# A product with gamma moved from VectorE to GpSimd: the last norm of the experts in a four-stage transformer kernel

## The chip, the core and the metric

The kernel runs on one core of one Trainium2 chip. The metric is device time in microseconds, the median of the runs. The engines go by their short names: PE (TensorE; PEld is its weight load), DVE (VectorE), ACT (ScalarE), POOL (GpSimd), and SP, which here only starts transfers. Each engine works through its own list of instructions in order, and semaphores order the engines among each other.

## The reference

Input x has 32 sequences of 256 tokens, 128 wide, in float32. Four layers follow each other, each added to its input after a plain layer norm:

```
x = x + attn_a(layernorm(x))   # 16 heads, full attention within a sequence
x = x + ffn(layernorm(x))      # 8 experts, the best 2 of them, then a norm
x = x + attn_b(layernorm(x))   # 8 heads in windows, then a norm and an MLP
x = x + ffn(layernorm(x))      # the same experts again
```

The change is at the end of `ffn`:

```
logits = x @ Wg + bg;  topk_w = softmax(top2(logits))
mixed  = sum over the two chosen experts of topk_w * (relu(x @ W1 + b1) @ W2 + b2)
y = mixed + x
return gamma * (y - mean(y)) * rsqrt(var(y) + 1e-5) + beta
```

## The kernel before

*Tiles and passes.* The 8192 tokens are cut into 16 tiles of 512, held as 128 partitions by 4 blocks by 128. The stages of a tile are called A, F1, B and F2. They run as a software pipeline: one pass has stage A of one tile, F1 of the one before it, and B and F2 of older ones. Stage B is cut in two, so that a pass has the end of B for one tile and the start of B for the next. There are ten kinds of pass; the full one is written once ahead of a loop and then run 11 times by the loop (`Fori`), and the others fill and drain the pipeline. In 13 passes A, the end of B and the end of F2 stand together.

*Lanes and the planner.* The work of a pass is three lists of steps, called lanes: A, B, and the experts' lane (`ffn_lane`), which runs F1's eight experts and then F2's. `lay_out` makes from them one order for each engine. It simulates the pass: `WORK` says which engines a step uses, one after the other, and for how long; `builds_on` says what it needs. Whenever an engine comes free, the step that can start first is taken, with a small preference for A, then B, then the experts. Within one lane the steps of an engine keep the lane's order. `ends` holds when a step is done for those that build on it; for a norm it is the end of its first entry, as the entry on POOL prepares something else. The order that comes out is fixed: `every_pass` writes each engine's instructions in it, and the waits are on counting semaphores (`sig`).

*The end of an experts' stage.* PE sums the experts in `acc`. On DVE `total` adds the stage's normalized input (`sum`, line 1143); `stats` (lines 991 to 1001) makes mean and variance; on POOL `stats` makes `rstd` by a power of -1/2 (line 793); on DVE `norm` with n = 1 scales four blocks (line 1009) and multiplies all of them with gamma (line 1017); `ffn_out` (line 1027) adds `resid`, which is the stage's input plus beta, made early on POOL (`norm` with n = 0, line 788). For F1 the sum is x2, the input of stage B: B's `stats`, `norm`, PE's `turn` (a transpose), `lo` and the projections follow. For F2 it is the output, which SP stores.

These steps are placed in the lane by `TRAIL`: while the other stage's experts start, after expert 0's beginning `stats` with n = 1, and ahead of expert 1's steps `norm` with n = 1 and `ffn_out`:

```
TRAIL = {0: (("stats", 1),), 1: (("norm", 1), ("ffn_out",))}
```

Since the lane runs one expert ahead (`AHEAD = 1`), the steps `hidden` and `gate` of the other stage's expert 1 (two each, c = 0 and 1) stand in the lane ahead of this `norm`, those of expert 2 behind it. `gate` is POOL's main work: a product of a hidden tile with the rows of its gates (line 821), which PE's `expert_out` (line 1371) takes. B's second norm uses the same lines 1009 and 1017 on DVE, and line 1020 for its beta.

*Around it.* SP loads the next x_in once A's `attn_out` has read the last one (line 1085), and A's `stats` of the next tile follows on DVE in the same pass.

Of the kernel before, what the change touches and what calls it, by code (L numbers as in the profile page):

```python
# [18 lines left out]
DIM = 128  # L19
# [105 lines left out]
for _f in (F1, F2):  # L125
    WORK.update({
        ("stats", _f): (("DVE", 1.6), ("Pool", 1.0)), ("norm", _f): (("DVE", 1.5), ("Pool", 1.27)),
        ("norm", _f, 1): (("DVE", 2.4),), ("turn", _f): (("PE", 0.42), ("ACT", 0.6)), ("lo", _f): (("DVE", 0.69),),
        ("logits", _f): (("PE", 1.2), ("DVE", 1.35)), ("route", _f): (("ACT", 0.2), ("DVE", 1.2)),
        ("gates", _f): (("PE", 0.12), ("DVE", 0.3)), ("mix", _f): (("PE", 0.95),),  # L130
        ("hidden", _f): (("PE", 0.75), ("ACT", 0.69)), ("gate", _f): (("Pool", 1.27),),
        ("expert_out", _f): (("PE", 0.95),), ("total", _f): (("DVE", 0.75),), ("ffn_out", _f): (("DVE", 0.69),)})
# [187 lines left out]
def lay_out(lanes, last=None):  # L320
# [46 lines left out]
    while left:  # L367
        best = None
        for engine in ENGINES:
            for n, queue in enumerate(queues[engine]):  # L370
                if not queue:
                    continue
                step, at, length = queue[0]
                since, slot = ready(engine, step, at)
                if since is None:
                    continue
                rank = (max(since + LATENCY, free[engine]), since + PATIENCE[n], n)
                if best is None or rank < best[:3]:
                    best = (*rank, engine, slot)
        t, _, n, engine, slot = best  # L380
        step, at, length = queues[engine][n].pop(0)
        left -= 1
        if engine == "PE":
            t += SWITCH * (mode(step) != array)
            array = mode(step)
        free[engine] = t + length
        op_ends[step, at] = t + length
        ops = work_of(step)
        if at == len(ops) - 1 or (step[0] == "norm" and at == 0):
            ends.setdefault(step, t + length)  # L390
        if slot is not None:
            key = key_of(step)
            slots[key], before[key] = slot, (holder.get((user_of(step), slot), (None, True)),)
            holder[user_of(step), slot] = (key, False)
        taken[engine].append((step, n))
# [67 lines left out]
    return 3 if name == "ffn_out" or name in ("stats", "norm") and args[0] == 1 else 2  # L463


VEC_STEPS = {A: 13, B: 22, F1: 37, F2: 37}


class Place:
# [30 lines left out]
def hybrid_kernel(nc, x, split_raw, wave_phase, wave_amp, direct_w, bias_rows, consts, out):  # L500
# [3 lines left out]
    with ExitStack() as ctx:  # L504
# [162 lines left out]
        for s in (F1, F2):  # L667
            signals(
                s, vec_step=VEC_STEPS[s], var_ready=2, rstd_ready=2, tok_ready=1, turned=1, hi_ready=1, lo_ready=1,
                logit_mm=1, logits_ready=1, gap_ready=1, gap_exped=1, gates_ready=1, gates_turned=1, gates_copied=1,  # L670
                gates_stored=16 * J, resid_ready=1, x_ready=1, totalled=1,
                hid_mm=EXPERTS * FC, hid_ready=EXPERTS * FC, hid_gated=EXPERTS * FC, out_mm=EXPERTS * FC,
                **{f"rows_loaded{i}": 16 * EXPERTS // GATE_SLOTS for i in range(GATE_SLOTS)})

# [106 lines left out]
        @block.gpsimd  # L781
        def _(pool):
            nc.gpsimd.memset(neg_half[:, :], -0.5).then_inc(neg_half_ready.sem, 1)
            pool.wait_ge(rest_loaded.sem, REST)
            pool.wait_ge(neg_half_ready.sem, 1)

            def add(s, dst, a, b):
                nc.gpsimd.tensor_tensor(dst[:, :, :], a[:, :, :], b, ALU.add).then_inc(sig[s, "resid_ready"].sem, 1)

            def stats(t, s, n):  # L790

                pool.wait_ge(sig[s, "var_ready"].sem, sig[s, "var_ready"].at(t, n + 1))
                nc.gpsimd.tensor_tensor(lane_of[s].rstd[:, :], lane_of[s].var[:, :], neg_half[:, :],  # L793
                                        ALU.pow).then_inc(sig[s, "rstd_ready"].sem, 1)

            def norm(t, s, n):
                if s in (F1, F2) and n == 0:

                    pool.wait_ge(sig[s, "tok_ready"].sem, sig[s, "tok_ready"].at(t, 1))
                    if s == F2:  # L800
                        pool.wait_ge(x_out_free.sem, x_out_free.at(t, 16))
                    add(s, lane_of[s].resid, x_from[s], over_blocks(d_col("beta_f", DIM)))
                elif s == B and n == 0:

                    pool.wait_ge(sig[B, "tok_ready"].sem, sig[B, "tok_ready"].at(t, 1))
                    add(s, lane_of[B].resid, lane_of[B].y, over_blocks(d_col("bo", DIM)))
                    add(s, resid2, x2, over_blocks(d_col("b2b", DIM)))
                elif s == B:

                    pool.wait_ge(sig[B, "tok_ready"].sem, sig[B, "tok_ready"].at(t, 2))  # L810
                    pool.wait_ge(sig[B, "resid_ready"].sem, sig[B, "resid_ready"].at(t, 2))
                    add(s, resid2, resid2, mid[:, :, :])

            def gate(t, s, e, c):

                slot = hid[:, (FC * e + c) % HID_SLOTS, :]
                if c == 0:
                    rows = sig[s, f"rows_loaded{e % GATE_SLOTS}"]
                    pool.wait_ge(rows.sem, rows.at(t, 16 * (e // GATE_SLOTS + 1)))
                pool.wait_ge(sig[s, "hid_ready"].sem, sig[s, "hid_ready"].at(t, FC * e + c + 1))  # L820
                nc.gpsimd.tensor_tensor(slot, slot, gate_rows[:, e % GATE_SLOTS, :],  # L821
                                        ALU.mult).then_inc(sig[s, "hid_gated"].sem, 1)

            every_pass(pool, "Pool", {"stats": stats, "norm": norm, "gate": gate})


# [84 lines left out]
        def _(vec):  # L911
# [92 lines left out]
            def norm(t, s, n):  # L1004
# [6 lines left out]
                if n == 0:  # L1011
                    last.then_inc(sig[s, "tok_ready"].sem, 1)
                    return
                own(s, last)
                settle(t, s)
                gamma, beta = ("gamma_b", "beta_b") if s == B else ("gamma_f", "beta_f")
                own(s, v.tensor_tensor(g.z[:, :, :], g.z[:, :, :], over_blocks(d_col(gamma, DIM)), ALU.mult))
                settle(t, s)
                if s == B:
                    v.tensor_tensor(mid[:, :, :], g.z[:, :, :], over_blocks(d_col(beta, DIM)),  # L1020
                                    ALU.add).then_inc(sig[s, "tok_ready"].sem, 1)

            def ffn_out(t, s):

                vec.wait_ge(sig[s, "resid_ready"].sem, sig[s, "resid_ready"].at(t, 1))
                g = lane_of[s]
                v.tensor_tensor(x_to[s][:, :, :], g.z[:, :, :], g.resid[:, :, :],
                                ALU.add).then_inc(sig[s, "x_ready"].sem, 1)
# [442 lines left out]
```

## Time and profile before

| what | value |
|---|---|
| median of 3 runs | 2373.62 us (2373.41 to 2375.15) |
| the profiled execution's own time | 2373.22 us |
| its span, first to last instruction | 2371.4 us |
| mean granted clock of PE | 0.954 of full speed |
| PE busy | 2090.9 us, 88% |
| DVE busy | 1443.0 us, 61% |
| ACT busy | 1100.6 us, 46% |
| POOL busy | 874.5 us, 37% |

The profile is one execution. Times in its rows are in microseconds from the start of the span. A busy share is a mean over stages that differ; which engine sets the time of a stage is read from the timeline of that stage and from who waits there.

### The profile page before, as it was taken

To read this page: it belongs to the slowest core of one execution; us is meant where nothing else is said; L and a number is where in the kernel's file an instruction comes from. 1 tells how busy PE (TensorE), PEld (TensorE's weight loads), DVE (VectorE), ACT (ScalarE), POOL (GpSimd) and SP (SyncE) were. 2 spreads that over 40 slices of the span, in tenths; PEclk is the share of its full clock that TensorE was granted. 3 is DMA by queue.
4 is the path that set the end of the run, shared out by engine and by line. 5 is a ranking of instruction groups with operands and counts; after the bars stand their busy time and mean duration, and the time that the engine had idled before them with its cause. 6 is when DMAs were issued, how large, how long until landed. Compare 5 with 4: busy or idle time off the path is not lost.

```text
span 2371.4 us, 47178 instructions
## 1 busy us (share of the span) xinstructions
PE 2090.9 (88%) x17952; PEld 1696.0 (72%) x17952; DVE 1443.0 (61%) x3558; ACT 1100.6 (46%) x1447; POOL 874.5 (37%) x709
## 2 busy tenths in 40 slices
PE   1677999999899898999989899898989999999876
PEld 1455777777777777777777677777767777777765
DVE  5446666667566565756656576675657656665441
ACT  2333645536354453635445364454535445453332
POOL 0031334344343433434343343444433343433523
PEclk9888999999999998999999999999999999999987
DMA  2010111101101110101110110111110111110101
GB/s 107 1 41 5 37 41 41 41 28 41 33 23 41 42 41 25 40 19 41 41 42 32 33 35 25 42 41 34 36 37 19 41 42 41 40 33 29 54 5 41
DMA packets 57512, 85.15 MB, mean 36 GB/s; under 512 B 5986, under 2 KB 24034, under 8 KB 57060
## 3 DMA queue, kind: packets, MB, share of 16 engines
q1 hardware_dynamic: 57316, 82.14, 11.1%
q8 instruction: 172, 2.82, 0.5%
q14 instruction: 24, 0.20, 0.0%
HBM read 77.40 MB, written 4.72 MB: 35 GB/s over the span
## 4 chain that ended last, share of the span: by engine, by line
PE 65%; DVE 20%; issue 9%; DMA 3%; ACT 2%; POOL 1%; SPq 0%; DVEq 0%; POOLq 0%; ACTq 0%
PE acc L1371 16%; PE one L1160 16%; PE bank L1251 9%; PE bank L1160 6%; PE one L1166 6%; PE one L1290 4%; PE bank L1256 3%; PE one L1329 2%; DMA x_in<-x_dram 2%; DVE B_sum L1009 2%; DVE q_st_A L1046 1%; DVE shift_A L1056 1%; PE bank L1223 1%; DVE F_stats L991 1%; PE acc L1363 1%
## 5 line engine op out<-in xcount | busy, mean ns | idle before, releaser
L821 POOL TENSOR_TENSOR scratch<-scratch,gate_rows 128x512 f32<-128x512 f32 x512 | 661.3, 1300 | 932.3 <-ACT scratch L903 721.3
L1371 PE MATMUL acc<-direct,scratch 128*128 128x128 f32 x4096 | 571.4, 284 | 5.0 <-POOL scratch L821 5.0
L1371 PEld LDWEIGHTS acc<-direct,scratch 128*128 128x128 f32 x4096 | 530.2, 195 | 58.4 <-POOL scratch L821 7.6
L903 ACT ACTIVATE scratch<-one,direct 128x512 f32<-128x512 f32 x512 | 351.4, 687 | 470.4 <-PE one L1160 467.6
L874 ACT ACTIVATE scratch<-bank 128x1024 f32<-128x1024 f32 (+1 forms) x384 | 348.5, 919 | 242.6 <-PE bank L1251 131.0
L1056 DVE TENSOR_REDUCE shift_A<-bank 128x4 f32<-128x1024 f32 x256 | 310.1, 1222 | 132.1 <-PE bank L1251 131.9
L1160 PE MATMUL one<-F_hi,w_hi 128*128 128x512 f32 x512 | 249.0, 486 | 5.7 <-DVE q_st_B L1062 5.7
L857 ACT ACTIVATE signed_hi<-bank,const 128x1024 fp32r<-128x1024 f32 (+1 forms) x176 | 185.2, 1070 | 146.1 <-PE bank L1223 81.7
L1160 PE MATMUL one<-F_lo,w_hi 128*128 128x512 f32 x512 | 207.7, 406 | 0.0
L1160 PE MATMUL one<-F_hi,w_lo 128*128 128x512 f32 x512 | 207.6, 405 | 0.0
L1256 PE MATMUL bank<-mask_bf,pick_bf 64*128 64x160 bf16 x2048 | 151.7, 241 | 0.0
L793 POOL TENSOR_TENSOR F_rstd<-F_var,neg_half 128x4 f32<-128x4 f32 x64 | 65.1, 1016 | 230.3 <-DVE F_var L1001 230.3
L1056 DVE TENSOR_REDUCE shift_B<-bank 128x4 f32<-128x640 f32 x128 | 103.0, 822 | 76.6 <-PE bank L1256 76.6
L1251 PE MATMUL bank<-k_st_A,q_st_A 32*128 32x256 f32 x1024 | 124.3, 337 | 13.1 <-DVE shift_A L1056 9.6
L1290 PE MATMUL one<-scratch,values_A 128*32 128x256 f32 x2048 | 132.7, 396 | 0.3 <-ACT scratch L874 0.3
L1160 PEld LDWEIGHTS one<-F_hi,w_hi 128*128 128x128 f32 x512 | 101.9, 199 | 32.1 <-DVE q_st_B L1062 9.9
L1251 PEld LDWEIGHTS bank<-k_st_A,q_st_A 32*128 32x128 f32 x1024 | 73.8, 189 | 69.4 <-issue 33.6
L1251 PE MATMUL bank<-k_st_B,q_st_B 64*128 64x160 f32 x512 | 81.2, 341 | 42.2 <-DVE k_st_B L1046 40.8
L1160 PEld LDWEIGHTS one<-F_lo,w_hi 128*128 128x128 f32 x512 | 99.6, 195 | 24.3
L1251 PE MATMUL bank<-q_st_A,k_st_A 32*128 32x256 f32 x1024 | 109.8, 308 | 5.8 <-DVE q_st_A L1062 4.1
L1160 PEld LDWEIGHTS one<-F_hi,w_lo 128*128 128x128 f32 x512 | 101.2, 198 | 3.4
L793 POOL TENSOR_TENSOR A_rstd<-A_var,neg_half 128x4 f32<-128x4 f32 x16 | 16.3, 1017 | 225.3 <-DVE A_var L1001 225.3
(176 smaller groups left out, 3599.3 us busy)
## 6 DMA issues: line engine op xcount, KB each, us to landing
gate_rows<-gates_far_F SPq DMA_DIRECT2D x256, 256.0 KB, 3.4
x_in<-x_dram SPq DMA_DIRECT2D x16, 256.0 KB, 3.3
out<-F_resid SPq DMA_DIRECT2D x16, 256.0 KB, 2.4
scratch<-split_raw_dram SPq DMA_DIRECT2D x1, 2180.0 KB, 10.2
gates_far_F<-gates_t SPq DMA_DIRECT2D x128, 4.0 KB
direct<-direct_dram SPq DMA_DIRECT2D x1, 1946.0 KB
scratch<-wave_phase_dram SPq DMA_DIRECT2D x1, 640.0 KB, 4.2
scratch<-wave_amp_dram SPq DMA_DIRECT2D x1, 640.0 KB, 5.1
```

The lines of the kernel that those rows point to most:

```text
L793: nc.gpsimd.tensor_tensor(lane_of[s].rstd[:, :], lane_of[s].var[:, :], neg_half[:, :], ALU.pow).then_inc(sig[s, "rstd_ready"].sem, 1)
L821: nc.gpsimd.tensor_tensor(slot, slot, gate_rows[:, e % GATE_SLOTS, :], ALU.mult).then_inc(sig[s, "hid_gated"].sem, 1)
L857: nc.scalar.activation(signed(t, s, n), proj_bank(t, s, n), ACT.Identity, scale=c_col("s_" + kind), **kw).then_inc(sig[s, "proj_hi"].sem, 1)
L874: nc.scalar.activation(probs_of[s][:, at:at + 2, 0:n], bank[:, t.slots["score", s, q, g], :, 0:n], ACT.Exp, scale=float(DH[s]) ** -0.5).th ...
L903: nc.scalar.activation(hid[:, n % HID_SLOTS, :], one_bank(t, "hidden", s, e, c), ACT.Relu, bias=d_col("b1", at=n)).then_inc(sig[s, "hid_re ...
L1056: v.tensor_reduce(dst[:, at:at + 2, :, 3 * DH[s]], src, AX_X, ALU.max, negate=True).then_inc(sig[s, "max_taken"].sem, 1)
L1160: last = mm(dst, a if tokens is None else b, b if tokens is None else a, start=(i == 0), stop=close and i == 2)
L1166: last = nc.tensor.transpose(dst[:, block_tokens(j)], src(j), ident)
L1251: last = mm(room[:, i, cols], stay[rows, c, block_tokens(2 * seq + blk)], move[rows, c, window(s, seq, blk)], start=True, stop=(s == A))
L1256: last = mm(room[:, i, cols], pick_bf[rows, half, :], mask_bf[rows, half, blk, :], start=False, stop=(half == 1))
L1290: last = mm(ot[VCOL * i:VCOL * (i + 1), window(s, seq, blk)], v_of[s][:, 2 * seq + blk, first:first + VCOL], probs_of[s][:, at, blk * SPAN ...
L1371: last = mm(by_block(acc[:, :])[:, j, :], hid[:, n % HID_SLOTS, block_tokens(j)], d_col("w2", DIM, n * DIM), start=False, stop=(n == FC * ...
```

## The change

The product with gamma of the experts' last norm (F1 and F2; not B's norm) goes from DVE to POOL. DVE signals `z_ready` after the four scalings, POOL multiplies in place and signals `scaled`, and `ffn_out` on DVE waits for that as well. The planner's costs follow: the norm is now 1.5 on DVE and then 1.27 on POOL, in place of 2.4 on DVE, and it counts as done when POOL's part is done. DVE's own steps with a `vec_step` count go from 37 to 35 a stage. As the costs change, the planner lays out all engines' orders anew.

```diff
-        ("norm", _f, 1): (("DVE", 2.4),), ("turn", _f): (("PE", 0.42), ("ACT", 0.6)), ...
+        ("norm", _f, 1): (("DVE", 1.5), ("Pool", 1.27)), ("turn", _f): (("PE", 0.42), ("ACT", 0.6)), ...
...
-        if at == len(ops) - 1 or (step[0] == "norm" and at == 0):
+        if at == len(ops) - 1 or (step[0] == "norm" and at == 0 and step[1:] not in ((F1, 1), (F2, 1))):
             ends.setdefault(step, t + length)
...
-VEC_STEPS = {A: 13, B: 22, F1: 37, F2: 37}
+VEC_STEPS = {A: 13, B: 22, F1: 35, F2: 35}
...
+                elif s in (F1, F2):
+
+                    pool.wait_ge(sig[s, "z_ready"].sem, sig[s, "z_ready"].at(t, 1))
+                    z = lane_of[s].z
+                    nc.gpsimd.tensor_tensor(z[:, :, :], z[:, :, :], over_blocks(d_col("gamma_f", DIM)),
+                                            ALU.mult).then_inc(sig[s, "scaled"].sem, 1)
...
+                if s != B:
+                    last.then_inc(sig[s, "z_ready"].sem, 1)
+                    return
                 own(s, last)
                 settle(t, s)
-                gamma, beta = ("gamma_b", "beta_b") if s == B else ("gamma_f", "beta_f")
-                own(s, v.tensor_tensor(g.z[:, :, :], g.z[:, :, :], over_blocks(d_col(gamma, DIM)), ALU.mult))
+                own(s, v.tensor_tensor(g.z[:, :, :], g.z[:, :, :], over_blocks(d_col("gamma_b", DIM)), ALU.mult))
...
             def ffn_out(t, s):
 
                 vec.wait_ge(sig[s, "resid_ready"].sem, sig[s, "resid_ready"].at(t, 1))
+                vec.wait_ge(sig[s, "scaled"].sem, sig[s, "scaled"].at(t, 1))
```

## Rows read from the trace of the kernel before

**Rows 1.** The page's first part: busy us, share of the span, instructions.
```profile
PE 2090.9 (88%) x17952; PEld 1696.0 (72%) x17952; DVE 1443.0 (61%) x3558; ACT 1100.6 (46%) x1447; POOL 874.5 (37%) x709
```
**Rows 2.** Windows: stretch, length, busy by engine, PEclk, DMA share, GB/s.
```profile
1072.00:1214.00 142.00, 131.75 (x1122) 107.78 (x1122) 86.62 (x220) 67.94 (x90) 54.03 (x45) 0.94 0.11 34
...
1071.00:1081.00 10.00, 5.47 (x25) 5.50 (x26) 4.58 (x19) 0.60 (x1) 2.49 (x3) 0.65 0.14 42
...
1171.00:1181.00 10.00, 7.40 (x62) 6.22 (x62) 7.40 (x21) 0.71 (x2) 3.56 (x4) 0.66 0.01 2
```
**Rows 3.** Groups of instructions, whole span, POOL line 788: busy us, mean ns.
```profile
L788 POOL TENSOR_TENSOR x<-x,direct 128x512 f32<-128x512 f32 x32 | 40.9, 1277 | 2.5 <-DVE F_y L1009 2.5
```
**Rows 4.** The tile F_sum: duration ns min/median/max, first and last start.
```profile
L1017 DVE TENSOR_TENSOR F_sum<-F_sum,direct x32: 691/693/1799, 191.2 to 2367.2; 128x512 f32<-128x512 f32 x32
L1027 DVE TENSOR_TENSOR x<-F_sum,x x16: 682/692/1649, 194.7 to 2241.1; 128x512 f32<-128x512 f32 x16
L1027 DVE TENSOR_TENSOR F_resid<-F_sum,F_resid x16: 684/1590/1606, 399.0 to 2368.0; 128x512 f32<-128x512 f32 x16
```
**Rows 5.** Timeline of DVE, F2's end: start us, us, instruction, [idle before].
```profile
1082.79 0.69 DVE L1017 TENSOR_TENSOR F_sum<-F_sum,direct 128x512 f32<-128x512 f32 x1
1086.72 1.94 DVE L1046 SCALAR_TENSOR_TENSOR reson<-bank,const,signed_hi 128x1024 fp32r<-128x1024 f32 x2 [3.24 <-ACT signed_hi L857]
1088.59 2.45 DVE L1009 TENSOR_SCALAR B_sum<-B_sum,B_mean,B_rstd 128x128 f32<-128x128 f32 x4
1091.07 0.69 DVE L1017 TENSOR_TENSOR B_sum<-B_sum,direct 128x512 f32<-128x512 f32 x1
...
1095.39 1.59 DVE L1027 TENSOR_TENSOR F_resid<-F_sum,F_resid 128x512 f32<-128x512 f32 x1
```
**Rows 6.** Timeline of DVE in the same pass, F1's end and B.
```profile
1147.05 0.69 DVE L1017 TENSOR_TENSOR F_sum<-F_sum,direct 128x512 f32<-128x512 f32 x1
1147.77 0.69 DVE L1027 TENSOR_TENSOR x<-F_sum,x 128x512 f32<-128x512 f32 x1
...
1151.74 1.12 DVE L1009 TENSOR_SCALAR B_y<-x,B_mean,B_rstd 128x128 f32<-128x128 f32 x4 [1.12 <-POOL B_rstd L793]
...
1209.84 0.69 DVE L1034 TENSOR_TENSOR B_lo<-one,B_hi 128x512 fp32r<-128x512 f32 x1 [1.95 <-ACT B_hi L844]
```
**Rows 7.** Timeline of POOL: the same pass, and the tail.
```profile
1087.92 2.78 POOL L821 TENSOR_TENSOR scratch<-scratch,gate_rows 128x512 f32<-128x512 f32 x2 [2.33 <-ACT scratch L903]
1092.65 1.28 POOL L788 TENSOR_TENSOR x<-x,B_sum 128x512 f32<-128x512 f32 x1 [1.96 <-DVE B_sum L1020]
...
1148.69 1.28 POOL L821 TENSOR_TENSOR scratch<-scratch,gate_rows 128x512 f32<-128x512 f32 x1 [2.53 <-ACT scratch L903]
...
2365.04 1.02 POOL L793 TENSOR_TENSOR F_rstd<-F_var,neg_half 128x4 f32<-128x4 f32 x1 [3.75 <-DVE F_var L1001]
```
**Rows 8.** Timeline of PE in the same pass.
```profile
1098.23 0.50 PE L1160 MATMUL bank<-B_hi,w_hi 128*128 128x512 f32 x1 [0.39 <-DVE q_st_A L1046]
...
1153.44 0.60 PE L1166 MATMUL one<-const,B_y 128*128 128x128 f32 x4
...
1173.60 0.50 PE L1251 MATMUL bank<-k_st_B,q_st_B 64*128 64x160 f32 x2 [3.30 <-DVE k_st_B L1046]
```
**Rows 9.** The chain that ended last: start us, us, what.
```profile
1213.93 3.66 issue
...
2300.88 1.12 DVE B_sum L1009 x4
```
**Rows 10.** Timeline of DVE in the tail.
```profile
2364.80 0.17 DVE L1001 SCALAR_TENSOR_TENSOR F_var<-F_m,F_quart 128x4 f32<-128x4 f32 x1
2366.10 1.12 DVE L1009 TENSOR_SCALAR F_sum<-F_sum,F_mean,F_rstd 128x128 f32<-128x128 f32 x4 [1.13 <-POOL F_rstd L793]
2367.25 0.69 DVE L1017 TENSOR_TENSOR F_sum<-F_sum,direct 128x512 f32<-128x512 f32 x1
2367.98 0.69 DVE L1027 TENSOR_TENSOR F_resid<-F_sum,F_resid 128x512 f32<-128x512 f32 x1
```

More of the change, by code:

```diff
@@ L127 @@
         ("stats", _f): (("DVE", 1.6), ("Pool", 1.0)), ("norm", _f): (("DVE", 1.5), ("Pool", 1.27)),
-        ("norm", _f, 1): (("DVE", 2.4),), ("turn", _f): (("PE", 0.42), ("ACT", 0.6)), ("lo", _f): (("DVE", 0.69),),
+        ("norm", _f, 1): (("DVE", 1.5), ("Pool", 1.27)), ("turn", _f): (("PE", 0.42), ("ACT", 0.6)), ("lo", _f): (("DVE", 0.69),),
         ("logits", _f): (("PE", 1.2), ("DVE", 1.35)), ("route", _f): (("ACT", 0.2), ("DVE", 1.2)),
@@ L670, in hybrid_kernel @@
                 logit_mm=1, logits_ready=1, gap_ready=1, gap_exped=1, gates_ready=1, gates_turned=1, gates_copied=1,
-                gates_stored=16 * J, resid_ready=1, x_ready=1, totalled=1,
+                gates_stored=16 * J, resid_ready=1, x_ready=1, totalled=1, z_ready=1, scaled=1,
                 hid_mm=EXPERTS * FC, hid_ready=EXPERTS * FC, hid_gated=EXPERTS * FC, out_mm=EXPERTS * FC,
@@ L1013, in norm @@
                     return
+                if s != B:
+                    last.then_inc(sig[s, "z_ready"].sem, 1)
+                    return
                 own(s, last)
                 settle(t, s)
-                gamma, beta = ("gamma_b", "beta_b") if s == B else ("gamma_f", "beta_f")
-                own(s, v.tensor_tensor(g.z[:, :, :], g.z[:, :, :], over_blocks(d_col(gamma, DIM)), ALU.mult))
+                own(s, v.tensor_tensor(g.z[:, :, :], g.z[:, :, :], over_blocks(d_col("gamma_b", DIM)), ALU.mult))
                 settle(t, s)
-                if s == B:
-                    v.tensor_tensor(mid[:, :, :], g.z[:, :, :], over_blocks(d_col(beta, DIM)),
-                                    ALU.add).then_inc(sig[s, "tok_ready"].sem, 1)
+                v.tensor_tensor(mid[:, :, :], g.z[:, :, :], over_blocks(d_col("beta_b", DIM)),
+                                ALU.add).then_inc(sig[s, "tok_ready"].sem, 1)
             def ffn_out(t, s):
                 vec.wait_ge(sig[s, "resid_ready"].sem, sig[s, "resid_ready"].at(t, 1))
+                vec.wait_ge(sig[s, "scaled"].sem, sig[s, "scaled"].at(t, 1))
                 g = lane_of[s]
```

## The prediction

> **What bounds the kernel now.** I read the page's first part, then busy time by stretches, then the group rows of the lines that the diff touches, then the timelines of DVE, POOL and PE where these lines run in one steady pass, and last the chain that ended last. The first part says that PE is the bound of the whole: busy 88% of the span, DVE 61%, POOL 37% [rows 1]. One steady pass, from the end of one experts' lane to the same point a pass later, takes about 142 us, of which PE is busy 131.75, DVE 86.62 and POOL 54.03 [rows 2]. So about 10 us of a pass are PE's to win, and two holes make most of it: the pass boundary, where the chain has 3.66 us of "issue" [rows 9], and the place where PE stands 3.30 us for k_st_B [rows 8], which DVE makes late because A's statistics, queued ahead of it, wait until x_in has landed. Over the 10 us with each hole the granted clock is 0.65 and 0.66 [rows 2], so after them PE runs partly at the lower of its two levels, 1.2 GHz. Neither hole is made by the product with gamma. What an edit to DVE and POOL can change is which of DVE's results reach PE late.
>
> **What the change removes.** The 32 products on DVE: 693 ns each in the median [rows 4], two a pass, so 1.4 us of DVE's 86.62 a pass and 32 x 0.693 = 22 us in all. What that is worth is read where they stand.
>
> F2's product starts at 1082.79 and takes 0.69; DVE is then idle 3.24 us, since the next instruction in its queue, A's first stack, waits for ACT's signed_hi [rows 5]. Taking the product out makes that idle time 3.9 us, and no later instruction starts sooner. The cover is that wait alone; if it were gone the product would be worth 0.69 us a pass.
>
> F1's product runs at 1147.05, ahead of the sum that makes B's input at 1147.77 [rows 6]. PE works through that time without a hole, so here it is B's start that counts, and that gets later, not earlier (below). The two `vec_step` waits that go with each product on DVE cost some 0.03 us each by the gap in the tail (2366.10 + 1.12 = 2367.22 to 2367.25 [rows 10]), and stand in the same covered places.
>
> **What it adds on POOL.** 32 instructions of the form of the beta sum: 128x512 float32, one operand a row broadcast over the blocks, which took 1277 ns [rows 3]. That is 32 x 1.28 = 41 us more on POOL's 874.5 [rows 1]; POOL is no bound by its sum. What it does lies in two things: the queue it stands in, and what it does to DVE.
>
> *The queue.* On every engine a lane's steps run in the lane's order. In the experts' lane the norm of step 1 comes behind both gates of the other lane's expert 1. On DVE nothing of that lane's lies between, but on POOL the new product stands behind gate (1,1). For F1 this gate ran at 1148.69, after 2.53 us of waiting for ACT, and ended at 1149.97 [rows 7]; the product then ends near 1149.97 + 1.28 + 0.05 = 1151.3, where before the sum itself started at 1147.77. B's input is thus 3.5 us later in each pass, and B's first norm would start at 1155.2 and not at 1151.74 [rows 6]. Behind the waiting sum on DVE stand B's statistics, norm and `lo`, and on PE B's turn. That turn now starts at 1153.44 [rows 8], 0.6 us after B's norm ended (1151.74 + 1.12). With PE's order as it is PE would stand 3.5 - 0.6 = 2.9 us in each of the 15 passes that have A beside it. But PE's order is made anew: the planner is told of the POOL step and that only its end frees the sum, so it can put the second experts' hidden and expert_out steps ahead of B's turn. There is also room at the other end: B's last `lo` ends at 1209.84 + 0.69 = 1210.5, and after the pass the chain has 3.66 us of "issue" from 1213.93 to 1217.6 before PE can use it [rows 6, 9], 7 us in all. So I count B's delay as covered: 0. The bounds are 0 and 2.9 x 15 = 43 us.
>
> *F2's product and DVE.* It stands behind F1's gate (1,1) and ahead of gate (2,0). Those two ran as one stretch from 1087.92 to 1090.70, and POOL was then free until 1092.65 [rows 7]. The product goes between them and pushes gate (2,0) to about 1090.7 to 1092.0. At that time DVE has no slack: from 1086.72 to 1097.0, the end of F2's sum, none of its instructions has idle time before it, and at 1098.23 PE waits 0.39 us for a q_st_A [rows 5, 8]. Beside the two gates B's four norm instructions took 2.45 us; the same four took 1.12 us in the tail of the run, with POOL idle [rows 5, 9]: one POOL stretch cost DVE 1.3. F2's last sum tells the same for an instruction with two operands in SBUF: 1590 ns in the median, beside gates, against 692 for F1's, which stood clear of most of them [rows 4]. With gate (2,0) moved to 1090.7 it meets B's product with gamma at 1091.07, of that form and at 0.69 now [rows 5]. The price of one such meeting is between 0 (it falls into a gap) and 1.3; I take 1.59 - 0.69 = 0.9, since it is an instruction of the same form that is met. It falls in the 13 passes that have A's start, B's end and F2's end together: 13 x 0.9 = 11.7 us, bounds 0 and 13 x 1.3 = 17.
>
> By the Trainium skill (SBUF — State Buffer, section Who interferes with whom) a DVE instruction with two SBUF inputs contends with a GpSimd instruction that reads SBUF, and the one that comes second blocks for the whole of the first. By that rule alone a full instruction of 1.28 us would be lost at each meeting, an estimate of 13 x 1.28 = 16.6 us, and the time 2390.5; the rows, where the wait is a part of one, give 11.7. The same skill (Perfetto Trace Analysis, section Optimizing Scalar/DVE Operations) says that moving work between these two engines "might not help".
>
> *The tail.* After the last expert nothing covers the norm: DVE norm 2366.10 + 1.12, product, sum at 2367.98 [rows 10]. By the rstd before it the hop to POOL is 0.07 (2364.80 + 0.17 to 2365.04) and the hop back 0.04 (2365.04 + 1.02 to 2366.10) [rows 7, 10]. New: 0.07 + 1.28 + 0.04 = 1.39 from the norm's end to the sum, in place of 0.76: +0.6 us, sure.
>
> *The sum.* The profiled execution took 2373.2, 0.4 below the median of 2373.6. 2373.2 + 0.6 + 11.7 + 0 = 2385.5.
>
> **The rivals.**
> 1. All of it is hidden: the new order moves POOL's product or B's norm so that they don't meet. The loss is the tail's 0.6: 2374. For it: POOL is busy only 54 of 142 us [rows 2]. Against it: POOL's order within the lane is fixed, and so is the meeting with B's norm as long as the two lanes keep step.
> 2. The planner's costs don't cover B's delay: PE stands for B's turn, 2.9 us x 15 on top of the tail: 2417. For it: PE had only 0.6 us to spare there. Against it: the planner sees the delay, and PE has experts' work to put in.
> 3. Faster, by the wait for x_in. PE stands 3.30 us because B's last stacks are queued on DVE behind A's statistics [rows 8]. If B runs 3.5 us later against A, the statistics may come while PE still has projections of B that need nothing from DVE. It decides at 3.3 us: so much work of PE's must stand between A's attn_out and the first instruction that needs what is queued behind the statistics, more than now. Fully won it is 3.3 x 13 = 43 us (2331), half won 2352. Against it: B's earlier stacks then stand behind the same wait, and the third projection needs the room that the first stack frees.
> 4. Faster, because DVE's 1.4 us a pass were on the path: 13 x 1.4 = 18, 2355. For it: DVE has no idle time from 1086.72 to 1097. Against it: F2's product lies ahead of a 3.24 us gap, and F1's under PE's work.
>
> **How the numbers follow.** Chances: the forecast 0.38 (its own range 2379 to 2392, from half a meeting a pass to the full price), rival 1 0.20, rival 2 0.12, rival 3 0.18, rival 4 0.12. A measurement of this kernel can tell about 0.2%, 4.7 us, from no change. Rivals 3 and 4 are faster: 0.30; rival 1 is the same: 0.20; the forecast and rival 2 are slower: 0.50. The range runs from 2350, where rival 4 and half of rival 3 are in, to 2412, where most of rival 2 is left out: 2 in 10 outside.
>
> **What the profile of the changed kernel would show.** POOL has 32 more 128x512 products of about 1.28 us, and DVE's group of 32 is gone; both are sure. F2: the 3.24 us gap ahead of A's first stack stays; B's norm and its product with gamma take more than the 2.45 + 0.69 us of now, by 0.9. F1: the product stands behind gate (1,1), B's first norm comes some 3.5 us later against the end of F1's experts, and PE's turn for B is put later without a wait for B_y. PE's hole ahead of B's maxima, or ahead of a projection of B, stays near 3.3 us. The tail is 0.6 us longer. I am wrong if the pass gets shorter: then the order made anew did more than the moved instruction, and the hole at x_in is where I would look first; or if B's norm and product keep their times, as then POOL's extra work meets nothing.

## The result: slower by 3.9%, and the profile after

The changed kernel takes 2466.91 us, median of 4 runs (2458.05 to 2474.75), against 2374.39 for the kernel before (4 runs): a ratio of 1.0387 with an interval of 1.0349 to 1.0426, or 92 us. That is outside the predicted range of 2350 to 2412. The profiled execution took 2470.35, its span is 2468.5.

The page's first part of the changed kernel:

```profile
PE 2178.9 (88%) x17952; PEld 1753.0 (71%) x17952; DVE 1450.1 (59%) x3526; ACT 1102.4 (45%) x1447; POOL 904.5 (37%) x741
```

Beside [rows 1]: POOL has 32 more instructions and DVE 32 fewer, as the change says. The row to stop at is PE's. It has the same 17952 matmuls, and they are busy 88.0 us longer (2178.9 - 2090.9), while the span is 97.1 longer. So most of the loss isn't PE waiting but PE running the same work more slowly: the mean granted clock (the share of TensorE's full 2.4 GHz that the chip lets it have) went from 0.954 to 0.923.

One steady pass of the changed kernel by windows, and 10 us in it (columns as in [rows 2]):

```profile
1257.00:1407.00 150.00, 137.95 (x1122) 111.43 (x1122) 89.96 (x220) 68.05 (x90) 56.78 (x47) 0.91 0.10 33
...
1317.00:1327.00 10.00, 8.80 (x72) 5.67 (x72) 5.97 (x20) 3.94 (x6) 0.00 (x0) 0.69 0.00 1
```

The pass is some 8 us longer than the 142 of [rows 2], for the same 1122 matmuls, at a clock of 0.91 in place of 0.94. The second row is a dip of the clock that the pass of before doesn't have at this place: there the 20 us up to F2's gates ran at 1.00 (next section).

F2's end on DVE, beside [rows 5], and POOL at the same time, beside [rows 7]:

```profile
1271.11 1.94 DVE L1054 SCALAR_TENSOR_TENSOR reson<-bank,const,signed_hi 128x1024 fp32r<-128x1024 f32 x2 [3.98 <-ACT signed_hi L863]
1272.97 3.46 DVE L1015 TENSOR_SCALAR B_sum<-B_sum,B_mean,B_rstd 128x128 f32<-128x128 f32 x4
1276.46 0.69 DVE L1025 TENSOR_TENSOR B_sum<-B_sum,direct 128x512 f32<-128x512 f32 x1
...
1280.78 1.60 DVE L1035 TENSOR_TENSOR F_resid<-F_sum,F_resid 128x512 f32<-128x512 f32 x1
```

```profile
1272.31 1.29 POOL L827 TENSOR_TENSOR scratch<-scratch,gate_rows 128x512 f32<-128x512 f32 x1 [2.66 <-ACT scratch L909]
1273.56 1.27 POOL L807 TENSOR_TENSOR F_sum<-F_sum,direct 128x512 f32<-128x512 f32 x1
1274.81 1.28 POOL L827 TENSOR_TENSOR scratch<-scratch,gate_rows 128x512 f32<-128x512 f32 x1
```

The product lies between the two gates, as predicted. DVE's wait ahead of A's first stack is 3.98 us, the 3.24 of before and the 0.69 of the product. B's four norm instructions take 3.46 in place of 2.45: 1.0 us more. B's product with gamma, which I had taken for the one that is hit, kept its 0.69, since POOL was done at 1276.09, ahead of it.

F1's end on POOL and DVE, beside [rows 7] and [rows 6], and PE's turn of B with the next hole, beside [rows 8]:

```profile
1339.56 1.27 POOL L827 TENSOR_TENSOR scratch<-scratch,gate_rows 128x512 f32<-128x512 f32 x1 [2.53 <-ACT scratch L909]
1340.79 1.29 POOL L807 TENSOR_TENSOR F_sum<-F_sum,direct 128x512 f32<-128x512 f32 x1
```

```profile
1342.18 0.69 DVE L1035 TENSOR_TENSOR x<-F_sum,x 128x512 f32<-128x512 f32 x1 [3.81 <-POOL F_sum L807]
...
1346.70 2.07 DVE L1015 TENSOR_SCALAR B_y<-x,B_mean,B_rstd 128x128 f32<-128x128 f32 x4 [0.62 <-POOL B_rstd L793]
...
1405.69 0.69 DVE L1042 TENSOR_TENSOR B_lo<-one,B_hi 128x512 fp32r<-128x512 f32 x1 [1.95 <-ACT B_hi L850]
1406.64 0.69 DVE L1151 TENSOR_TENSOR F_sum<-acc,F_y 128x512 f32<-128x512 f32 x1 [0.26 <-PE acc L1379]
```

```profile
1348.90 0.65 PE L1174 MATMUL one<-const,B_y 128*128 128x128 f32 x4 [0.45 <-DVE B_y L1015]
...
1360.97 0.79 PE L1168 MATMUL bank<-B_hi,w_hi 128*128 128x512 f32 x1 [2.70 <-DVE q_st_B L1054]
```

The sum of F1 waits 3.81 us for POOL, since the product stands behind the gate. Yet PE waits for B's norm only 0.45, and the hole at x_in has moved from k_st_B's scores to a projection, 2.70 in place of 3.30. B's last `lo` now ends just 0.26 us ahead of what the next total waits for.

The tail, beside [rows 10]:

```profile
2462.54 1.12 DVE L1015 TENSOR_SCALAR F_sum<-F_sum,F_mean,F_rstd 128x128 f32<-128x128 f32 x4 [1.13 <-POOL F_rstd L793]
2465.10 0.69 DVE L1035 TENSOR_TENSOR F_resid<-F_sum,F_resid 128x512 f32<-128x512 f32 x1 [1.45 <-POOL F_sum L807]
```

From the norm's end (2463.66) to the sum it is 1.44 us in place of 0.76, 0.7 more. All that can be seen of the moved product has the size foretold; none of it makes 92 us.

*Where in the pass it is lost.* To find the place I took the start of DVE's total of F2 as zero of each steady pass (8 or 9 passes of a run) and averaged when DVE starts its landmarks after it. "gelu_out" is the sum at the end of stage B's MLP, "gates" the copy of F2's gates after the router.

| us from F2's total | F2 sum | gelu_out | F2 gates | F1 total | F1 sum | B's norm | last B lo | pass |
|---|---|---|---|---|---|---|---|---|
| before | 23.20 | 41.98 | 62.37 | 67.03 | 75.54 | 79.50 | 136.32 | 140.45 |
| after | 23.95 | 41.80 | 68.94 | 74.08 | 85.95 | 90.49 | 147.31 | 148.26 |

F1's total is 7.05 us later, and 6.75 of that comes between gelu_out and F2's gates: 27.1 us in place of 20.4. Nothing of the moved products stands there: F2's has ended some 24 us earlier, F1's comes some 15 us later. The pass as a whole is 7.8 us longer, and 12 full passes of that make 94.

### The profile page after: what moved, and what is told of

Same layout as the page of the kernel before. It is cut to its first block, busy times and chain, and to the rows that moved or that the text cites. A ratio compares the mean times of both kernels' runs of the same rounds, so it can differ in the third digit from the quotient of the medians.

```text
span 2468.5 us, 47101 instructions
## 1 busy us (share of the span) xinstructions
PE 2178.9 (88%) x17952; PEld 1753.0 (71%) x17952; DVE 1450.1 (59%) x3526; ACT 1102.4 (45%) x1447; POOL 904.5 (37%) x741
## 4 chain that ended last, share of the span: by engine, by line
PE 58%; DVE 18%; issue 10%; POOL 5%; DMA 5%; ACT 2%; SPq 1%; POOLq 0%; DVEq 0%; ACTq 0%
PE one L1168 13%; PE acc L1379 12%; PE bank L1259 7%; PE bank L1168 7%; PE one L1174 5%; PE one L1298 5%; POOL scratch L827 3%; PE bank L1264 3%; DVE shift_A L1064 3%; PE one L1337 2%; DVE B_sum L1015 2%; DMA x_in<-x_dram 2%; DMA gate_rows<-gates_far_F 2%; DVE q_st_A L1054 1%; PE bank L1231 1%
## 5 line engine op out<-in xcount | busy, mean ns | idle before, releaser
L827 POOL TENSOR_TENSOR scratch<-scratch,gate_rows 128x512 f32<-128x512 f32 x512 | 653.0, 1284 | 1103.6 <-ACT scratch L909 815.2
L1379 PEld LDWEIGHTS acc<-direct,scratch 128*128 128x128 f32 x4096 | 535.7, 195 | 64.4 <-POOL scratch L827 11.5
L1379 PE MATMUL acc<-direct,scratch 128*128 128x128 f32 x4096 | 565.0, 282 | 6.0 <-POOL scratch L827 6.0
L1168 PE MATMUL one<-F_hi,w_hi 128*128 128x512 f32 x512 | 254.4, 497 | 0.0
L1264 PE MATMUL bank<-mask_bf,pick_bf 64*128 64x160 bf16 x2048 | 160.4, 250 | 0.0
L1298 PE MATMUL one<-scratch,values_A 128*32 128x256 f32 x2048 | 148.1, 432 | 0.3 <-ACT scratch L880 0.3
L1168 PE MATMUL bank<-B_hi,w_hi 128*128 128x512 f32 x192 | 89.2, 465 | 42.6 <-DVE q_st_B L1054 35.5
L888 ACT ACTIVATE ot_sb<-one 128x512 f32<-128x512 f32 x64 | 38.3, 598 | 162.5 <-PE one L1298 162.5
L1298 PEld LDWEIGHTS one<-scratch,values_A 128*32 128x32 f32 x2048 | 64.4, 122 | 58.4 <-issue 29.6
```

The source lines that it names most:

```text
L1168: last = mm(dst, a if tokens is None else b, b if tokens is None else a, start=(i == 0), stop=close and i == 2)
L1264: last = mm(room[:, i, cols], pick_bf[rows, half, :], mask_bf[rows, half, blk, :], start=False, stop=(half == 1))
L1298: last = mm(ot[VCOL * i:VCOL * (i + 1), window(s, seq, blk)], v_of[s][:, 2 * seq + blk, first:first + VCOL], probs_of[s][:, at, blk * SPAN ...
L1379: last = mm(by_block(acc[:, :])[:, j, :], hid[:, n % HID_SLOTS, block_tokens(j)], d_col("w2", DIM, n * DIM), start=False, stop=(n == FC * ...
```

## The experiments

The question was what the longer stretch comes from: the moved instruction (its queue on POOL and the meeting with DVE), or the orders of all engines, which the planner made anew from the changed costs. In the kernels with the old order, all engines keep the order of before, and the moved product is put into POOL's queue by hand. Ratios are against runs of the kernel before on the same chip, with the interval behind.

**1. Both products on POOL, old order, behind the gate.** So it is in the full passes; in those that fill and drain the pipeline the product stands ahead of the gates.

```diff
-        ("norm", _f, 1): (("DVE", 1.5), ("Pool", 1.27)), ...
+        ("norm", _f, 1): (("DVE", 2.4),), ...
...
+AHEAD_OF_GATES = {0: (("stats", 1), ("norm", 1)), 1: (("ffn_out",),)}
...
-                for name, *args in TRAIL.get(e, ()):
+                for name, *args in (TRAIL if "next A" in running and "F2 end" in running else AHEAD_OF_GATES).get(e, ()):
...
+            if engine == "Pool":
+                for on in range(upto, len(lanes[n])):
+                    if any(e == "Pool" for e, _ in work_of(lanes[n][on])):
+                        break
+                    if lanes[n][on] in (("norm", F1, 1), ("norm", F2, 1)):
+                        order += lanes[n][upto:on + 1]
+                        upto = on + 1
+                        break
```

> All engines keep the order of the kernel before; only the product with gamma stands on POOL, behind gate (1,1) in the full passes (12 of them) and right behind rstd in the others. Theory Q (the place in POOL's queue and the meeting on DVE make the loss): F1's sum comes 3.5 us later, PE stands 2.9 us for B's turn, B's norm at F2's end takes 3.4 us in place of 2.4: 12 x (2.9 + 1.0) = 47 us on 2374, about 2421. Theory O (the order that the planner makes anew is the loss): the moved instruction costs little, about 2374 to 2390.

Measured 2429.74 us, 1.0228 (1.0202 to 1.0253). So without any new order there is a loss too, but of another make: the pass is 144.60 us, F2's gates come at 63.36, nearly as before, and the sum of F1 at 80.08, 4.5 us late. Here PE does wait. Its timeline at F1's end:

```profile
1172.66 0.50 PE L1177 MATMUL one<-F_hi,w_hi 128*128 128x512 f32 x1 [1.17 <-DVE A_y L1095]
...
1176.51 0.66 PE L1183 MATMUL one<-const,B_y 128*128 128x128 f32 x4 [1.55 <-DVE B_y L1024]
```

A_y stands behind the waiting sum in DVE's queue, B_y needs the sum; together 2.7 us a pass, near the 2.9 of rival 2. The waits of PE over the whole run (us, times, longest) bear it out; the kernel before has a single wait for that B_y, of 4.4 us, and none for this A_y:

```profile
PE one L1183 <- DVE B_y L1024: 20.4, 13, 1.8
PE one L1177 <- DVE A_y L1095: 14.0, 12, 1.2
```

**2. The same with the product ahead of the gates.**

```diff
-TRAIL = {0: (("stats", 1),), 1: (("norm", 1), ("ffn_out",))}
+TRAIL = {0: (("stats", 1), ("norm", 1)), 1: (("ffn_out",),)}
...
```

> As the run above, but the product stands on POOL right behind rstd, ahead of gates (1,0) and (1,1), in every pass. Theory Q: F1's sum is 0.7 us later (1.28 + 0.1 in place of 0.69), of which PE has 0.6 to spare, F2's product runs in DVE's idle time ahead of A's first stack and meets nothing: 2374 to 2380. Theory O: the same, 2374 to 2380. If it were the work on POOL itself, wherever it stands, about 2400 or more.

Measured 2387.83, 1.0043 (1.0029 to 1.0057). The steady pass is 140.65 us against 140.45, and every landmark lies within 0.5 us of before: with the gate out of its way the moved product costs the steady pass nothing. The 0.4% that is left (which misses the expected 2374 to 2380) lies in the passes that fill and drain the pipeline; what makes it there wasn't followed up. Experiments 1 and 5 have the product ahead of the gates in those passes too, so a part of their loss can be of this kind.

**3. The new orders, and the product stays on DVE.** The kernel before, with the changed kernel's costs for the planner.

```diff
-        ("norm", _f, 1): (("DVE", 2.4),), ...
+        ("norm", _f, 1): (("DVE", 1.5), ("Pool", 1.27)), ...
...
-        if at == len(ops) - 1 or (step[0] == "norm" and at == 0):
+        if at == len(ops) - 1 or (step[0] == "norm" and at == 0 and step[1:] not in ((F1, 1), (F2, 1))):
```

> The order that the planner makes for the change, on all engines, but the product stays on DVE as before. Theory Q: the waits at F1's sum (3.8 us of DVE) and the meeting at B's norm (1.0 us) go, the rest of the order is harmless: 2374 to 2400. Theory O: the stretch ahead of F1's total stays 4.9 us longer and B's turn stays where the new order has put it: 2374 + 12 x 4.9 = 2433 or more, up to 2455.

Measured 2437.74, 1.026 (1.0229 to 1.029). Nothing is moved, and two thirds of the loss are there. F2's gates come at 67.60, as late as in the changed kernel. The stretch shows it by windows and in PE's next block of A's values:

```profile
1297.00:1301.00 4.00, 3.45 (x20) 2.11 (x24) 3.83 (x12) 1.09 (x2) 0.00 (x0) 0.50 0.00 0
1301.00:1305.00 4.00, 4.00 (x40) 2.23 (x33) 0.91 (x1) 1.20 (x2) 0.00 (x0) 0.72 0.00 0
```

```profile
1300.19 3.42 PE L1290 MATMUL one<-scratch,values_A 128*32 128x256 f32 x32
```

The clock is at 0.50 for 4 us, its lower level of 1.2 GHz, and a block of 32 matmuls that took 1.93 us before (below) takes 3.42.

**4. The change, replanned with the product ahead of the gates.** The changed kernel with the edit of TRAIL of experiment 2.

```diff
-TRAIL = {0: (("stats", 1),), 1: (("norm", 1), ("ffn_out",))}
+TRAIL = {0: (("stats", 1), ("norm", 1)), 1: (("ffn_out",),)}
```

> The changed kernel with the norm's step moved in the experts' lane to right behind its statistics, so that the product stands on POOL ahead of gate (1,0); the planner makes its orders anew with that. Theory Q: 3 us of F1's sum and 1 us of B's norm come back a pass: about 2420. Theory O: it is one more order, and its time has nothing to do with the queue: 2440 to 2480.

Measured 2462.19, 1.0357 (1.0338 to 1.0377). The queue on POOL is free now (F1's total to its sum 8.2 us, before 8.5), and the time is that of the changed kernel within the intervals. So the gate in front of the product is not what makes the loss, though with this edit the order is a new one too.

**5 and 6. One product at a time, old order, behind the gate.** As experiment 1, with the POOL step for F1 alone or for F2 alone (for F2 with TRAIL as it was in every pass).

```diff
...
-                elif s in (F1, F2):
+                elif s == F1:
...
```

> All engines in the order of before, F2's product on DVE as before; only F1's product on POOL, behind gate (1,1) in the full passes. Theory Q, queue part alone: F1's sum 3.5 us later and the whole rest of the pass with it: 12 x 3.3 = 40 us, about 2415. If contention at F2's end was most of the loss with the old order: under 2395.

```diff
...
-                elif s in (F1, F2):
+                elif s == F2:
...
```

> All engines in the order of before, F1's product on DVE as before; only F2's product on POOL, behind F1's gate (1,1). Contention alone: B's four norm instructions take 3.4 in place of 2.4 us and the pass gets 1.0 to 1.6 us longer: 2388 to 2395. If the meeting on DVE costs nothing: 2375.

F1 alone: 2413.78, 1.0156 (1.0127 to 1.0185). F2 alone: 2396.62, 1.0077 (1.005 to 1.0104). The two add up, 1.56 + 0.77 = 2.33% against 2.28% for both. So in the old order the moved products have a price of their own, two thirds of it with F1's product and one third with F2's. F1's shows in the full passes (3.26 us longer each, in the table at the end); F2's full passes are only 0.62 us longer, some 7 of the 17 us of its profiled execution, and the rest lies in the passes that fill and drain. The meeting at F2's end shows as the median of a single norm instruction of B (ns, min/median/max; the kernel before, then F2's run), while B's product stays at 692:

```profile
L1009 DVE TENSOR_SCALAR B_sum<-B_sum,B_mean,B_rstd x64: 333/338/1317, 257.8 to 2301.7; 128x128 f32<-128x128 f32 x64
...
L1023 DVE TENSOR_SCALAR B_sum<-B_sum,B_mean,B_rstd x64: 333/706/1329, 256.8 to 2319.0; 128x128 f32<-128x128 f32 x64
L1033 DVE TENSOR_TENSOR B_sum<-B_sum,direct x16: 691/692/696, 258.8 to 2319.3; 128x512 f32<-128x512 f32 x16
```

**7 and 8. One product at a time, with its own entry in the planner's costs.** The product of the other stage stays on DVE, with its old entry.

```diff
-        ("norm", _f, 1): (("DVE", 1.5), ("Pool", 1.27)), ...
+        ("norm", _f, 1): (("DVE", 1.5), ("Pool", 1.27)) if _f == F1 else (("DVE", 2.4),), ...
...
```

> Only F1's product on POOL, its entry in the planner's costs changed with it, orders made anew; F2 as before in both. The first half of the pass then keeps the order of before up to F1's total. Theory Q (B's late start is carried to the end of the pass, whatever the order): 2410 to 2420. Theory O (the order made anew is lossy only where F2's shorter entry shuffles the stretch ahead of F1's total; B's late start alone is covered, as the prediction had it): 2374 to 2390.

```diff
-        ("norm", _f, 1): (("DVE", 1.5), ("Pool", 1.27)), ...
+        ("norm", _f, 1): (("DVE", 1.5), ("Pool", 1.27)) if _f == F2 else (("DVE", 2.4),), ...
...
```

> Only F2's product on POOL, its entry changed with it, orders made anew; F1's product on DVE as before. Theory O: the stretch from B's end to F1's total is 5.9 us longer by the new order and 1.3 by contention: 12 x 7 = 84 us, 2440 to 2460. Theory Q: contention alone, 2385 to 2395.

F1: 2370.95, 0.9977 (0.9958 to 0.9996). F2: 2474.63, 1.041 (1.0382 to 1.0438). Both lie outside what was expected, F1's a little below its range and F2's 15 us above. That splits the case in two. F1's half, which cost 1.56% in the old order, costs nothing in an order that knows of the delay. Its timelines show how it is covered: the sum waits as long as in the changed kernel, PE stands 0.45 for B_y, and B's last `lo` ends right ahead of the next total.

```profile
1149.78 0.69 DVE L1037 TENSOR_TENSOR x<-F_sum,x 128x512 f32<-128x512 f32 x1 [3.80 <-POOL F_sum L807]
...
1212.77 0.69 DVE L1044 TENSOR_TENSOR B_lo<-one,B_hi 128x512 fp32r<-128x512 f32 x1 [1.95 <-ACT B_hi L850]
1213.72 0.69 DVE L1153 TENSOR_TENSOR F_sum<-acc,F_y 128x512 f32<-128x512 f32 x1 [0.26 <-PE acc L1381]
```

```profile
1156.50 0.65 PE L1176 MATMUL one<-const,B_y 128*128 128x128 f32 x4 [0.45 <-DVE B_y L1015]
```

F2's half alone loses as much as the whole change, and there it is the other way about: 0.77% in the old order, 4.1% in its own.

**9. The change as made, but F2's entry for the planner stays as it was.** Both products run on POOL; the line of costs is that of experiment 7, and POOL's step of F2 is put in place as in experiment 1.

```diff
-        ("norm", _f, 1): (("DVE", 1.5), ("Pool", 1.27)), ...
+        ("norm", _f, 1): (("DVE", 1.5), ("Pool", 1.27)) if _f == F1 else (("DVE", 2.4),), ...
...
```

> The change as made, both products on POOL, only that the planner's entry for F2's norm stays at 2.4 on DVE (F1's is the new one); F2's product stands behind F1's gate (1,1). Theory O (F2's shorter entry makes an order that starves PE ahead of F1's total, and that is most of the loss): f1_replanned plus the contention of f2_old_behind, 2371 + 18 = 2389, range 2380 to 2400. If the moved product of F2 needs the new order, or the loss comes from both products together: 2440 or more.

Measured 2375.48, 1.0013 (0.9996 to 1.0031), below the 2380 to 2400 expected. The whole loss is gone, with both products on POOL. The meeting at F2's end is still there:

```profile
1231.07 3.46 DVE L1023 TENSOR_SCALAR B_sum<-B_sum,B_mean,B_rstd 128x128 f32<-128x128 f32 x4
```

Against experiment 7, which differs by F2's move alone, it is 0.36% more, 8.5 us, or by the two intervals an estimated 2 to 15. That is what the move of F2's product costs in this order.

**10. F2's entry alone, and no instruction moved.** The kernel before, with 1.5 and 1.27 in place of 2.4 in the planner's costs for F2.

```diff
-        ("norm", _f, 1): (("DVE", 2.4),), ...
+        ("norm", _f, 1): (("DVE", 1.5), ("Pool", 1.27)) if _f == F2 else (("DVE", 2.4),), ...
...
-        if at == len(ops) - 1 or (step[0] == "norm" and at == 0):
+        if at == len(ops) - 1 or (step[0] == "norm" and at == 0 and step[1:] != (F2, 1)):
```

> The kernel before, all products on DVE; only the planner's entry for F2's norm is 1.5 on DVE and 1.27 on POOL in place of 2.4. No instruction changes its engine. Theory O: the stretch ahead of F1's total gets 6 us longer in 11 to 12 passes: 2440 to 2460. If the moved product made the loss of f2_replanned: 2374 to 2385.

Measured 2458.03, 1.0352 (1.0337 to 1.0367): 83.8 us, against 92 for the whole change, and from an order alone. Experiments 9 and 10 are the two halves of one test, and both say the same. That the planner's costs here don't fit what runs is not the reason: in experiment 8 they fit, and it is as slow. PE's timeline of the stretch, first in the kernel before, then here:

```profile
1128.63 0.27 PE L1160 MATMUL one<-w_hi,F_hi 128*128 128x8 f32 x1
...
1129.99 0.66 PE L1166 MATMUL one<-const,shift_A 128*128 128x128 f32 x4
1130.58 1.93 PE L1290 MATMUL one<-scratch,values_A 128*32 128x256 f32 x32
...
1133.55 0.33 PE L1352 MATMUL one<-const,gates 128*128 128x128 f32 x1 [0.37 <-DVE gates L1132]
```

```profile
1309.07 0.25 PE L1160 MATMUL one<-w_hi,F_hi 128*128 128x8 f32 x1
...
1310.48 0.50 PE L1251 MATMUL bank<-k_st_A,q_st_A 32*128 32x256 f32 x4
1310.82 0.40 PE L1251 MATMUL bank<-q_st_A,k_st_A 32*128 32x256 f32 x4
1312.34 0.50 PE L1251 MATMUL bank<-k_st_A,q_st_A 32*128 32x256 f32 x4 [1.12 <-ACT scratch L874]
1313.21 0.50 PE L1251 MATMUL bank<-q_st_A,k_st_A 32*128 32x256 f32 x4 [0.36 <-DVE shift_A L1056]
1314.34 1.12 PE L1166 MATMUL one<-const,shift_A 128*128 128x128 f32 x4 [0.63 <-DVE shift_A L1056]
1315.38 3.00 PE L1290 MATMUL one<-scratch,values_A 128*32 128x256 f32 x32
...
1318.98 0.33 PE L1352 MATMUL one<-const,gates 128*128 128x128 f32 x1
```

Each begins with the first of the router's twelve logits matmuls. Before, these are followed at once by the turn of a shift, A's values, one block of A's scores (1132.44 to 1133.18, not shown), and F2's gates. In the new order two blocks of scores stand between the logits and the values, with no expert among them, and PE waits for ACT's exponentials and DVE's maxima, 1.12 + 0.36 + 0.63 = 2.1 us. The values behind that take 3.00 us in place of 1.93, and F2's gates come only after them. The clock by windows over the same time:

```profile
1308.00:1312.00 4.00, 3.22 (x33) 2.86 (x32) 3.02 (x19) 1.76 (x2) 1.28 (x1) 1.00 0.02 4
1312.00:1316.00 4.00, 2.66 (x20) 1.70 (x24) 3.86 (x13) 1.41 (x3) 0.00 (x0) 0.77 0.00 0
1316.00:1320.00 4.00, 4.00 (x46) 2.31 (x37) 1.32 (x2) 1.42 (x2) 0.00 (x0) 0.80 0.00 0
```

And the whole stretch from gelu_out to F2's gates, before and here:

```profile
1114.00:1134.50 20.50, 20.13 (x203) 15.31 (x202) 16.16 (x51) 12.33 (x16) 7.36 (x6) 1.00 0.00 1
```

```profile
1293.00:1320.00 27.00, 24.70 (x220) 18.54 (x219) 18.27 (x52) 12.87 (x17) 8.60 (x7) 0.94 0.01 1
```

Before, PE was busy 20.13 of 20.5 us at a clock of 1.00; it had nothing to win there. Now it stands 2.3 us, and the rest of the 6.5 us is work at the lower clock and 17 more matmuls in the stretch than before. (Those 17 ran ahead of gelu_out in the kernel before, and losing them made the part up to gelu_out only 0.6 us shorter. Experiment 3, with both entries changed, lost less than this one with F2's alone: the orders that come of the entries don't add.)

**11. F1's entry alone, and no instruction moved.** As experiment 10, with F1 in place of F2.

```diff
-        ("norm", _f, 1): (("DVE", 2.4),), ...
+        ("norm", _f, 1): (("DVE", 1.5), ("Pool", 1.27)) if _f == F1 else (("DVE", 2.4),), ...
...
```

> The kernel before, all products on DVE; only the planner's entry for F1's norm is the new one. The order is that of f1_replanned. If that run's small gain is the order's, and POOL's product still costs it something: 2355 to 2368. If the order is just as good as that of before: 2371 to 2378.

Measured 2368.46, 0.9969 (0.9957 to 0.9981), between the two ranges expected. So the little that experiment 7 gained is the order's too; moving F1's product adds nothing that these runs can tell (0.9977 against 0.9969).

**12. F1's product alone, ahead of the gate, replanned.** Experiment 7 with the edit of TRAIL of experiment 2.

```diff
...
-TRAIL = {0: (("stats", 1),), 1: (("norm", 1), ("ffn_out",))}
+TRAIL = {0: (("stats", 1), ("norm", 1)), 1: (("ffn_out",),)}
...
```

> Only F1's product on POOL, ahead of gate (1,0), entry for F1's norm changed with it; F2 as before. F1's sum is then 0.7 us later, the planner's order nearly that of before, and B's delay is as small: 2372 to 2382. Theory Q with its loss in POOL's work itself: 2390 or more.

Measured 2369.76, 0.9975 (0.9961 to 0.9989), just under the 2372 to 2382 expected: the same as with the product behind the gate, another sign that a fitting order covers F1's delay. Experiments 7, 11 and 12 lie 0.2 to 0.3% below the kernel before, at the edge of what can be told.

**All together, by steady pass.** Below are the landmarks in us from F2's total as above, then PE's busy and idle time in the pass, and the sum over windows of 5 us of (1 - granted clock) x length, which is the time that the clock withheld.

| kernel | F2 gates | F1 sum | pass | PE busy | PE idle | withheld |
|---|---|---|---|---|---|---|
| before | 62.37 | 75.54 | 140.45 | 129.08 | 11.37 | 4.92 |
| after | 68.94 | 85.95 | 148.26 | 136.39 | 11.87 | 11.93 |
| new order, product on DVE (3) | 67.60 | 81.31 | 145.27 | 134.25 | 11.02 | 9.86 |
| F2's entry only (10) | 68.45 | 81.59 | 147.10 | 134.15 | 12.95 | 9.51 |
| both, F2's entry kept (9) | 63.40 | 80.08 | 141.68 | 131.05 | 10.63 | 6.83 |
| both, old order (1) | 63.36 | 80.08 | 144.60 | 129.96 | 14.64 | 5.87 |
| F1, old order (5) | 62.28 | 78.94 | 143.71 | 129.83 | 13.88 | 5.71 |
| F2, old order (6) | 63.28 | 76.43 | 141.07 | 129.03 | 12.04 | 5.13 |
| F1, replanned (7) | 62.04 | 78.73 | 140.30 | 130.16 | 10.14 | 5.87 |

The rows are of one profiled execution each; that of experiment 9 took 2387.13 us, 11.7 above its median, so its pass is up to 1 us too long here.

There are two ways of losing here. In the old order the moved product makes PE wait: idle time is up by 3.3 us in experiment 1, and the clock withholds only 1.0 more. In the new order PE is idle 1.6 us more (10), 0.5 (after) or no longer than before (3), but the clock withholds 4.6 us (10), 7.0 (after) or 4.9 (3) more. A reader who looks only for new waits finds a small part of the loss.

## Why the prediction was wrong

*The main term, F2's meeting: 13 x 0.9 = 11.7 us.* Place, cause and size held, the victim did not: B's norm took 1.0 us more, and its product with gamma nothing. That the sizes agree is partly luck, as the 0.9 was worked out for the product. In a fitting order F2's move costs 8.5 us (9 against 7), in the old one 18 (6). By the Trainium skill (SBUF — State Buffer, section Who interferes with whom) the engine that comes second on the shared ports blocks for the whole of the first one's instruction. The rows agree: POOL's stretch grew from 2.78 to 3.78 us (1272.31 to 1276.09), the norm from 2.45 to 3.46, and in both kernels the norm ended 0.34 us after POOL's last instruction (1091.04 after 1090.70, 1276.43 after 1276.09). The 1.0 us lies between the 0.9 taken from the rows and the 1.28 of the estimate by that rule.

*The tail: 0.6 us.* Measured 0.7.

*F1's delay: taken as covered, 0, with bounds of 0 and 43 us.* The delay is there (from F1's total to its sum 11.9 us in place of 8.5), its price with an unchanged order is there too (1.56%, 37 us, against rival 2's 43), and a new order does cover it (experiment 7, 0.9977, with the 0.45 us that PE waits for B_y).

*The failed step* is the sentence "But PE's order is made anew: the planner is told of the POOL step and that only its end frees the sum, so it can put the second experts' hidden and expert_out steps ahead of B's turn." I used the new order as a remedy for one wait and charged nothing for what it does to the rest of the pass. The runs showed the price: the changed kernel's orders with no product moved cost 61 us (experiment 3). F2's entry is what does it: 1.5 on DVE and 1.27 on POOL in place of 2.4, and done when POOL's part is. By that alone the planner laid the stretch between gelu_out and F2's gates differently: 83.8 us, seven times the main term. No term of the sum and none of the four rivals is "the new order is worse in a place where nothing is moved". My own test for being wrong looked for it on the wrong side only: "if the pass gets shorter: then the order made anew did more than the moved instruction". It got longer by that.

The rows could have given a warning, though no size. [rows 2] show what a hole costs beside its own length, a clock of 0.65 over the 10 us around it. A pass with 131.75 of 142 us busy and a clock of 1.00 outside its holes has far more to lose by a new order than to win, so the case of a worse order deserved a chance and a price: one more hole like the two that are there.

*The rivals.* 1 (all hidden) is nearest to what the move is worth in a fitting order: 1.0013 in experiment 9, though by F1's order paying for F2's meeting, and not because they don't meet. 2 is what the old order does. 3: the hole at x_in did shrink with B's delay, from 3.30 to 2.70, but moved to a projection, as the argument against it said. 4: DVE's 1.4 us a pass were not on the path: no kernel with the product moved beats experiment 11, where it isn't.

*What stays open.* That F2's entry makes the loss, through the order, is shown by experiments 9 and 10. Of the 92 us of the changed kernel its order makes 61 with nothing moved (experiment 3); the other 31 come only with the products on POOL in that order (1.0387 against 1.026), more than three times what F2's move costs in experiment 9 and twice the 14 us of F2's own order (8 against 10), and no run takes them apart. The rows show that the changed kernel's pass is 3.0 us longer than that of experiment 3 (148.26 against 145.27), 1.3 of it by F2's sum (23.95 against 22.67). What in the order takes the clock down was read from the rows and not tested by itself: no kernel put only the two blocks of scores back. Nor was it followed how the changed entry turned into this order.

## What to carry to other kernels

Where a program lays out the order of all engines from a table of costs, an edit to the table is a change of its own: run it without the moved instruction, and the moved instruction without it, before either is judged. Compare PE's busy time for the same count of matmuls before looking for waits; 88 us more busy time at 17952 matmuls, beside a mean granted clock of 0.923 in place of 0.954, pointed to the clock at once. And look at the whole pass against fixed landmarks: the longer stretch was some 24 us behind one of the moved products and 15 us ahead of the other.

## What the runs showed of the hardware that was not expected

The granted clock fell with PE hardly idle. Later in the same pass of the changed kernel:

```profile
1372.00:1377.00 5.00, 5.00 (x59) 4.24 (x59) 3.48 (x6) 1.29 (x2) 2.49 (x2) 1.00 0.00 0
1377.00:1382.00 5.00, 4.75 (x65) 4.04 (x62) 4.07 (x20) 1.41 (x2) 0.00 (x0) 0.93 0.02 3
1382.00:1387.00 5.00, 5.00 (x47) 3.29 (x46) 0.57 (x1) 1.39 (x2) 1.27 (x1) 0.50 0.00 0
1387.00:1392.00 5.00, 5.00 (x40) 4.41 (x42) 1.81 (x3) 0.70 (x1) 0.00 (x0) 0.55 0.00 0
```

PE's only wait in the 10 us ahead of the fall was 0.25 us. What it did before was B's scores with their masks, 64x160, and between them the twelve logits matmuls of the router, 128x8 (1378.83 to 1380.33); then some 10 us ran at half clock. Averaged over the passes this second dip withholds 2.4 us a pass in the changed kernel (125 to 140 us from F2's total), 2.3 in experiments 9 and 7 (115 to 130), and none in the kernel before. It comes with F1's new order, and experiment 7 is no slower for it. The dip ahead of F2's gates had logits before it as well, with waits of 1.6 to 2.1 us behind them. Before, F2's logits ran at a clock of 1.00 that stayed, and so did F1's (1192.61 to 1194.11), with B's scores just ahead of them. So scores and logits alone don't bring the fall; what does stays open.
